# Low parts of the gated products moved from VectorE to GpSimd, with narrower waits at the block edge

### Which function is being tuned?

```python
x = x + (einsum(x, W0[cat]) + b0[cat])                 # layer 0, per batch row
x = x + (lora(x, A[lang], B[lang]) + emb[lang])        # layer 1, rank 16
# layer 2: an expert and a shared gated feed-forward, D = 512, FF = 2048
expert = (gelu(x @ Wi0[e]) * (x @ Wi1[e])) @ Wo[e]
shared = (gelu(x @ sWi0) * (x @ sWi1)) @ sWo
w = softmax(relu(concat(expert[:, 0], shared[:, 0]) @ g0) @ g1)
x = x + expert * w[0] + shared * w[1]
# layer 3: causal EMAs, gates, a projection and a layer norm over the features
...
out = einsum(soma * gate, Wout)
x = x + (out - mean) / sqrt(var + 1e-5) * gamma + beta
```

### Which lines change?

The four subtractions that make `p_lo` in each quad move from VectorE to GpSimd: tiles 0 and 2 ahead of the linear weights' low part (`up_rest(1, ...)`), tiles 1 and 3 behind it. GpSimd's long subtractions are cut to pieces of 512 columns. ScalarE's copy of the first product waits for one low part where it waited for four, and VectorE waits for all four ahead of its write to tile 3. The next block's first up weights are loaded and combined sooner. The differences of `combos` read z from PSUM, and the four layer norms of half 1 are put between the last of its subtractions; the first `up` of a block waits bank by bank for them, where it waited for all four at once. The gate's last small matmul and the first gate terms change place.

```diff
@@ sync, body: the first up weights of the next block
                 load_g0(0)
                 loads(GATE_AT, shared, QF)
                 loads(GATE_AT + 1, shared, QF)
+                loads(GATE_AT + 2, shared, QF)
                 sp.wait_ge(gate_term, blk * 2 * KT + KT)
                 load_g0(1)
-                loads(GATE_AT + 2, shared, QF)
+                if nxt:
+                    row1, j1 = row_of(blk + 1)
+                    expert1 = load_id(2, row1, 4)
+                    for s in range(2):
+                        sp.wait_ge(up_split, passes + PASSES - 1 + s)
+                        up_weight(s, bass.ds(expert1, 1), 0)
...
@@ gpsimd
             def up_rest(s, blk, q):
                 pool.wait_ge(up_hi_ready, blk * PASSES + 2 * q + s + 1)
-                pool.tensor_tensor(flat(w_lo[s])[:, 0:OPERANDS], raw[s][:, :, :].rearrange("p s n -> p (s n)"),
-                                   flat(w_hi[s])[:, 0:OPERANDS].bitcast(F32), ALU.subtract).then_inc(up_split, 1)
+                for at in (slice(0, 2), slice(2, 4), slice(4, 6), slice(6, 7)):
+                    cols = slice(at.start * PAIR, at.stop * PAIR)
+                    ins = pool.tensor_tensor(flat(w_lo[s])[:, cols], raw[s][:, at, :].rearrange("p s n -> p (s n)"),
+                                             flat(w_hi[s])[:, cols].bitcast(F32), ALU.subtract)
+                ins.then_inc(up_split, 1)
...
+            def low(blk, q, order, i):
+                pool.wait_ge(p_hi_ready, (blk * NQ + q) * 4 + order)
+                pool.tensor_tensor(p_lo[:, i, :], units[:, i, :], p_hi[:, i, :].bitcast(F32), ALU.subtract).then_inc(p_lo_ready, 1)
...
                     down_rest(blk, q, side)
                     if isinstance(q, int) and q == NQ - 1:
+                        for order, i in ((1, 0), (2, 2), (3, 1), (4, 3)):
+                            low(blk, q, order, i)
                         return
                     up_rest(0, blk, q + 1)
                     combine(1, blk, q + 1)
                     if isinstance(blk, int) and blk == 0 and 1 <= q <= 2 * PRE:
                         part_rest(q - 1)
+                    low(blk, q, 1, 0)
+                    low(blk, q, 2, 2)
                     up_rest(1, blk, q + 1)
+                    low(blk, q, 3, 1)
+                    low(blk, q, 4, 3)
...
                 quad(NQ - 1, 1)
+                if nxt:
+                    combine(0, blk + 1, 0)
+                    combine(1, blk + 1, 0)
                 for i in range(TT):
                     inverse_std(blk * (HV * TT) + i, i)
                 if nxt:
-                    pool.wait_ge(temp_done, blk * (HV * KT) + HV * KT)
-                    combine(0, blk + 1, 0)
                     up_rest(0, blk + 1, 0)
-                    combine(1, blk + 1, 0)
@@ tensor, up
+                def row_free(i):
+                    if not (isinstance(blk, int) and blk == 0):
+                        pe.wait_ge(scaled_ready, blk * (HV * TT) - TT + i)
                 pe.wait_ge(up_split, n + 1)
                 if first:
                     pe.wait_ge(z_ready, blk * (HV * KT) + HV * KT)
-                    if not (isinstance(blk, int) and blk == 0):
-                        pe.wait_ge(scaled_ready, blk * (HV * TT))
+                    pe.wait_ge(t_sum_ready, blk * 8 + 2)
+                    row_free(1)
...
                 product(X0, s, A11, lambda k: zed(k, 0))
                 if first:
+                    row_free(2)
...
                 product(X1, s, S2, lambda k: t_parts(T2, k))
                 if first:
+                    row_free(3)
...
                 product(X2, s, S3, lambda k: t_parts(T3, k))
+                if first:
+                    row_free(4)
                 product(X3, s, S1, lambda k: t_parts(T1, k))
@@ tensor, body: the gate, and the rows of half 1
-                down(blk, last, 1, 1, no_wait, start=False, tiles=((0, 2), (0, 3), (1, 0), (1, 1)))
+                down(blk, last, 1, 1, no_wait, start=False, tiles=((0, 2), (0, 3)))
                 pe.wait_ge(gate_norm, blk * 2 + 2)
                 pe.matmul(ps[:, GATE_W_BANK, 0:2], ones_row[:, :], gate_s[:, 6:8], start=True, stop=True).then_inc(gate_w_done, 1)
-                down(blk, last, 1, 1, no_wait, start=False, tiles=((1, 2), (1, 3)))
+                down(blk, last, 1, 1, no_wait, start=False, tiles=((1, 0), (1, 1), (1, 2), (1, 3)))
...
                             pe.wait_ge(z_ready, per_tile + (HV * KT + KT + (i + 1) % KT + 1))
+                            pe.wait_ge(t_sum_ready, blk * 8 + 8 + (2, 4, 7, 7)[i])
@@ scalar, copy_first
-                            act.wait_ge(p_lo_ready, (blk * NQ + q) * 4)
+                            act.wait_ge(p_lo_ready, (blk * NQ + q) * 4 - 3)
@@ vector, combos
-                def new(j, k, a, b, after=None):
+                def new(j, k, m, other, after=None):
...
-                    dve.tensor_tensor(t_sum(j, k), a, b, ALU.subtract).then_inc(t_sum_ready, 1)
+                    dve.scalar_tensor_tensor(t_sum(j, k), ps[:, Z_BANK + m, :], c_col[:, bass.ds(row, 1), m:m + 1].rearrange("p a k -> p (a k)"), other,
+                                             ALU.add, ALU.subtract).then_inc(t_sum_ready, 1)
...
-                rest(t_sum(T4, 0), t_parts(T4, 0))
-                for j, k in ((T2, 0), (T2, 1), (T3, 0), (T3, 1), (T4, 1)):
-                    rest(t_sum(j, k), t_parts(j, k))
-                for m in (2, 3):
-                    rest(z(m, 1), (tile(z_hi, m, 1), tile(z_lo, m, 1)))
+                low((T4, 0), (T2, 0), (T2, 1), (T3, 0), (T3, 1))
+                for i in range(2):
+                    norm(i)
+                low((T4, 1),)
+                norm(2)
+                z_low(2)
+                norm(3)
+                z_low(3)
@@ vector, sums
                     add(u3, X[2], u2, 3, 1)
+                    if s == 0 and not (isinstance(blk, int) and blk == 0 and isinstance(q, int) and q == 0):
+                        dve.wait_ge(p_lo_ready, at)
                     add((units[:, 3, :], other)[s], X[3], u3, 4, 2)
@@ vector, quad
                     sums(0, q)
+                    if gate:
+                        gate_terms(0)
...
                     sums(1, q)
-                    low(q, 1, 0)
-                    low(q, 2, 2)
                     for m in range(2):
                         emptied(ffn, 2 * q - 1, 1, m, first and ffn == 0)
-                    low(q, 3, 1)
                     for m in range(2, KT):
                         emptied(ffn, 2 * q - 1, 1, m, first and ffn == 0)
-                    low(q, 4, 3)
```

More of the change, by code:

```diff
@@ L380, in body @@
                     expert1 = load_id(2, row1, 4)
-                    for s in range(2):
-                        sp.wait_ge(up_split, passes + PASSES - 1 + s)
-                        up_weight(s, bass.ds(expert1, 1), 0)
                     sp.wait_ge(down_split, blk * NQ + NQ)
@@ L452, in up_rest @@
                 pool.wait_ge(up_hi_ready, blk * PASSES + 2 * q + s + 1)
-                pool.tensor_tensor(flat(w_lo[s])[:, 0:OPERANDS], raw[s][:, :, :].rearrange("p s n -> p (s n)"),
-                                   flat(w_hi[s])[:, 0:OPERANDS].bitcast(F32), ALU.subtract).then_inc(up_split, 1)
+                for at in (slice(0, 2), slice(2, 4), slice(4, 6), slice(6, 7)):
[3 more added lines that the diff above has]
+                ins.then_inc(up_split, 1)
             def down_rest(blk, q, side):
                 pool.wait_ge(down_hi_ready, blk * NQ + q + 1)
-                at = slice(2 * side, 2 * side + 2)
-                pool.tensor_tensor(w_lo[2][:, at, :], raw[2][:, :, :], w_hi[2][:, at, :].bitcast(F32), ALU.subtract).then_inc(down_split, 1)
+                for f in range(2):
+                    ins = pool.tensor_tensor(w_lo[2][:, 2 * side + f, :], raw[2][:, f, :], w_hi[2][:, 2 * side + f, :].bitcast(F32), ALU.subtract)
+                ins.then_inc(down_split, 1)
+            def low(blk, q, order, i):
+                pool.wait_ge(p_hi_ready, (blk * NQ + q) * 4 + order)
+                pool.tensor_tensor(p_lo[:, i, :], units[:, i, :], p_hi[:, i, :].bitcast(F32), ALU.subtract).then_inc(p_lo_ready, 1)
             def part_rest(n):
                 pool.wait_ge(part_hi, n + 1)
-                pool.tensor_tensor(part_raw, part_raw, part_hi_out, ALU.subtract).then_inc(part_split, 1)
+                for f in range(2):
+                    ins = pool.tensor_tensor(part_raw[:, f, :], part_raw[:, f, :], part_hi_out[:, f, :], ALU.subtract)
+                ins.then_inc(part_split, 1)
             def inverse_std(n, i):
@@ L1201, in x_lo, with combos, last_sum @@
                 dve.tensor_tensor(lo, xs(h), hi.bitcast(F32), ALU.subtract).then_inc(x_lo_ready, 1)
-            def combos(blk):
+            def combos(blk, norm=lambda i: None):
                 def z(m, h):
                     return tile(acc[:, 1], m, h)
-                def new(j, k, a, b, after=None):
```

(59 more changed lines are left out.)

### What does the profiler show before the change?

The page is one execution under the profiler, slowest core; times in us unless marked ns, Lnnn a source line. Parts: engine busy times, 40 slices in busy tenths (PEclk is TensorE's granted clock), DMA queues, the critical chain, the costliest instruction groups (busy, mean ns, idle before and its releaser), DMA issues. The chain is left out here.

```text
span 2670.6 us, 33393 instructions
## 1 busy us (share of the span) xinstructions
PE 2554.1 (96%) x11184; PEld 2088.0 (78%) x11184; DVE 1954.5 (73%) x2789; ACT 966.2 (36%) x1304; POOL 1169.8 (44%) x767
## 2 busy tenths in 40 slices
PE   6999999999899999999989999999998999999998
PEld 5788888877677888877767788887776788888786
DVE  7677777768767776776877776777777767777677
ACT  5333333343433333334343333332444333333342
POOL 3666665400365565530045555553005555564300
PEclk9999999999999999999989999999999999999999
DMA  5222322123111112121311111212221111121220
GB/s 173 95 95 101 115 98 71 71 87 135 47 56 48 47 55 70 48 100 74 127 45 52 50 53 55 71 39 103 103 95 48 56 56 55 47 69 46 102 83 32
DMA packets 66653, 198.37 MB, mean 74 GB/s; under 512 B 8118, under 2 KB 8630, under 8 KB 60150
## 3 DMA queue, kind: packets, MB, share of 16 engines
q1 hardware_dynamic: 66550, 197.12, 21.0%
HBM read 174.03 MB, written 23.07 MB: 74 GB/s over the span
## 5 line engine op out<-in xcount | busy, mean ns | idle before, releaser
L1305 DVE TENSOR_TENSOR act<-ps,act 128x512 f32<-128x512 f32 x576 | 389.8, 686 | 116.9 <-PE ps L525 96.9
L453 POOL TENSOR_TENSOR w_lo_b<-raw_b,w_hi_b 128x1792 fp32r<-128x1792 f32 x64 | 277.4, 4335 | 441.7 <-ACT w_hi_b L854 441.7
L523 PE MATMUL ps<-p_hi,w_lo_c 128*128 128x512 f32 x1024 | 400.0, 391 | 0.0
L525 PE MATMUL ps<-p_hi,w_hi_c 128*128 128x512 f32 x1024 | 398.8, 389 | 0.0
L524 PE MATMUL ps<-p_lo,w_hi_c 128*128 128x512 f32 x1024 | 398.8, 389 | 0.0
L957 ACT ACTIVATE p_hi<-units 128x512 fp32r<-128x512 f32 x256 | 160.3, 628 | 641.2 <-DVE units L1311 459.7
L523 PE MATMUL ps<-z_hi,w_lo_a 128*128 128x512 f32 x768 | 310.8, 405 | 77.3 <-DVE act L1540 30.7
L453 POOL TENSOR_TENSOR w_lo_a<-raw_a,w_hi_a 128x1792 fp32r<-128x1792 f32 x64 | 260.6, 4073 | 247.0 <-ACT w_hi_a L854 247.0
L1335 DVE TENSOR_TENSOR p_lo<-units,p_hi 128x512 fp32r<-128x512 f32 x256 | 339.4, 1347 | 26.5 <-ACT p_hi L957 20.2
L1342 DVE TENSOR_TENSOR acc<-ps,acc 128x512 f32<-128x512 f32 x480 | 303.6, 681 | 0.7
L524 PE MATMUL ps<-z_lo,w_hi_a 128*128 128x512 f32 x768 | 303.2, 395 | 0.0
(11 more groups left out here) (241 smaller groups left out, 5120.2 us busy)
## 6 DMA issues: line engine op xcount, KB each, us to landing
raw_a<-Wi_in SPq DMA_DIRECT2D x64, 512.0 KB, 3.3
raw_b<-Wi_in SPq DMA_DIRECT2D x64, 512.0 KB, 3.3
raw_c<-Wo_in SPq DMA_DIRECT2D x64, 512.0 KB, 3.6
wide<-g_in SPq DMA_DIRECT2D x8, 1024.0 KB, 5.8
w_hi_a<-pre_hi SPq DMA_DIRECT2D x8, 1024.0 KB, 4.8
w_lo_a<-pre_lo SPq DMA_DIRECT2D x8, 1024.0 KB, 7.6
w_hi_b<-pre_hi SPq DMA_DIRECT2D x8, 1024.0 KB, 4.8
w_lo_b<-pre_lo SPq DMA_DIRECT2D x8, 1024.0 KB, 7.0
```

Of the source, the lines that this page charges most:

```text
L453: pool.tensor_tensor(flat(w_lo[s])[:, 0:OPERANDS], raw[s][:, :, :].rearrange("p s n -> p (s n)"), flat(w_hi[s])[:, 0:OPERANDS].bitcast(F32 ...
L523: pe.matmul(dst, w[1], v[0], start=first, stop=False)
L525: return pe.matmul(dst, w[0], v[0], start=False, stop=last)
L1305: dve.tensor_tensor(dst, ps[:, bank, :], other, ALU.add).then_inc(sum_ready, 1)
```

### How long did it take before?

| what | value |
|---|---|
| median of 3 runs | 2672.15 us (2671.61 to 2672.56) |
| the profiled execution's own time | 2672.4 us |
| its span in the profile | 2670.6 us |
| TensorE (PE) busy | 2554.1 us, 96% |
| VectorE (DVE) busy | 1954.5 us, 73% |
| ScalarE (ACT) busy | 966.2 us, 36% |
| GpSimd (POOL) busy | 1169.8 us, 44% |
| mean granted TensorE clock | 0.986 |
| DMA | 198.37 MB, 74 GB/s |

### What was predicted before the run?

The prediction took TensorE to set the time, with gains only at the edges of the blocks: 28 + 28 + 4 = 60 us, 2672 - 60 = 2612 us, range 2600 to 2632 us.

### Did it help?

| | before | after |
|---|---|---|
| median, us | 2671.95 (2671.61 to 2672.56) | 2599.91 (2599.05 to 2600.74) |
| profiled execution, its own time / span, us | 2672.4 / 2670.6 | 2599.05 / 2597.2 |
| PE / DVE / ACT / POOL busy, us | 2554.1 / 1954.5 / 966.2 / 1169.8 | 2529.3 / 1658.9 / 967.4 / 1547.8 |
| mean granted clock | 0.986 | 0.995 |

Both medians are of four runs.

A forecast was written before the change was run, and what follows sets the result against it.

The forecast's parts named there:

- TensorE is never idle in a steady quad: Inside a steady quad: 111 matmuls in 25 us, so the 339 us of low parts taken off VectorE shorten nothing.
- small waits: Short waits on the copy of the first product, the gate's earlier matmul and the combos: some 4 us more won.
- The first gap: At three block edges the first product waits 10 us for all four layer norms: 3 x 9.5 = 28 us won.
- The second gap: In quad 1 of four blocks the first product's copy waits for four low parts: 4 x 7 = 28 us won.
- GpSimd has the time for the four low parts: On GpSimd, 1.24 us a low part, 5 us a quad: busy 23 of about 29 us, so it holds.
- The strongest way to the other side: GpSimd's chain late, VectorE's sums then TensorE wait: 1.3 us in 60 quads, 78 us lost, 2690 us; slower 0.04.

### Why was the prediction wrong?

The main cause of the 72 us is that ScalarE's copy of the first product, for which TensorE waits, came late in most quads: in quad 1 of each block by 5 us, in an ordinary quad by 0.3 us. Quads 0 to 2 gave 27.0 us and the quads behind them 26.1, of which some 9 go to the gate's terms, behind which VectorE's next sums came late. The second cause is that the first products of a block waited for all four layer norms, and the edges of the blocks gave 19.9 us. What cured the copy is not the move to GpSimd: with the low parts put back on VectorE and all else as changed the kernel took 2601.24 us against 2599.91, and TensorE's wait for the copy was 3.9 us against 4.0. It is two small things beside the move. GpSimd's subtractions of 1792 and 1024 columns, cut to pieces of at most 512, gave 38 us by themselves (2634.19 us); the copy's wait for one low part instead of four gave 19 us by itself (2653.6 us); both together with the move, and the block edge as before, gave 47 us (2624.33 us). The changes at the block edge alone, with the gate's terms one quad later, gave 35 us (2636.46 us), and 10 us of the 47 and the 35 overlap.

- **TensorE is never idle in a steady quad, so nothing is to be won there: wrong, and this is the step that failed.** The quads behind quad 2 gave 26.1 us, where the prediction had some 4 us for all small waits, the gate's order and the differences of z together. An ordinary quad took 30.25 us and takes 29.92, about 12 us over the 40 quads between quads 3 and 13; 5 us lie in quad 3, and 9 us in the quad behind the gate's first terms, where the changes at the block edge alone gave nearly as much. TensorE was shown busy for 249.98 of 250 us, since the modelled end of a matmul covers a short stall; but its weight load waited, and that was there to read in the trace of before (weight loads' waits from 830 to 1130 us: ten quads, 4.0 us, 0.4 us each):

```profile
PEld ps L523 <- ACT units L922: 4.0, 10, 0.4
```

- **The cut of GpSimd's subtractions had no term in the sum.** It gave 38 us by itself. The page of the kernel before had two signs of it: a low part on VectorE took 1347 ns in the mean (339.4 us for 256), a sum of the same size with one input in PSUM 686 ns, and the weight loads' idle time for the copy was 49.8 us over the span, where the wait of the matmuls themselves was 28.9 us:

```profile
L1305 DVE TENSOR_TENSOR act<-ps,act 128x512 f32<-128x512 f32 x576 | 389.8, 686 | 116.9 <-PE ps L525 96.9
...
L523 PEld LDWEIGHTS ps<-z_hi,w_lo_a 128*128 128x128 f32 x768 | 146.3, 190 | 132.8 <-ACT units L922 49.8
```

- **The first gap, TensorE's wait for the layer norms at three edges, 28 us: too much.** The edges gave 19.9 us. The wait for the norms fell as forecast, from 30.7 to 4.5 us, and the changes at the block edge alone won 26.4 us there. But TensorE's wait for a `z_lo` inside layer 3 grew from 6.4 to 8.7 us, and new waits of 2.5 us for GpSimd's first weight split came up. With the low parts back on VectorE the edges were 4.6 us shorter: there GpSimd has the next block's weights combined before layer 3 begins, and where it holds the low parts these combinations stand beside VectorE's first subtraction of layer 3 (1.21 us instead of 0.69), for which TensorE waits 5.1 us instead of 0.8 over the three edges.
- **The second gap, TensorE's wait for the copy in quad 1 of each block, 28 us: the size was right (27.0 us), the reason only in part, so the match is partly luck.** The prediction gave it all to the narrower wait. By itself that won 7.1 us in quads 0 to 2: TensorE then waited 3.55 us for VectorE's next sum, which stands behind the four low parts in program order. Cutting the subtractions alone won 13.3 us there. With both, the block edge as changed and the low parts on VectorE, it was 21.7 us; with the low parts on GpSimd as well, 27.0.
- **GpSimd has the time for the four low parts: right.** It was busy 1547.8 us, 24 us a quad where 23 were forecast, though a low part took 1.51 us in the mean and not 1.24. VectorE did wait for it ahead of its write to tile 3, 38.5 us in 15 times, but TensorE's waits for VectorE's sums in the quads stayed at 1.0 us.
- **The strongest way to the other side, GpSimd's low parts late in every quad, 2690 us: near a real case, by another link.** The prediction had VectorE's sums wait for them. With the copy waiting for all four low parts again it was ScalarE's copy that came late, TensorE waited 68.0 us in 60 times, and the kernel took 2686.6 us. That the two times are close is luck.
- **The sum.** Forecast 28 + 28 + 4 = 60 us; measured 19.9 at the edges + 27.0 in quads 0 to 2 + 26.1 behind them + 0.4. The direction was right and the range missed by 0.1 us on its low side. The first gap was 8 us too large and the small waits 22 us too small; the two errors partly cancel, so the near miss says little for the sum.
- **The clock.** TensorE's busy time fell by 24.8 us with the number of matmuls unchanged, and the mean granted clock rose from 0.986 to 0.995: TensorE worked less at 1.2 GHz behind gaps. Behind the gap of 5.4 us in quad 1 of the second block it started a matmul every 0.43 us from 752 to 757 us, where the usual distance is 0.23, and the window of 10 us showed a clock of 0.66; after the change the same work is in windows at 1.00.

### What carries over to other kernels?

An engine shown busy in all of a window need not be at its floor: count its instructions in equal windows, or the distance of a mark that repeats, and look at the weight loads' waits as well. A wait for the last of several results is worth narrowing to the one that is overwritten, but the next wait in program order then shows, so follow both. Before work is moved from one engine to the other, try the long instruction beside it in pieces: here short GpSimd instructions in place of long ones gave 38 us of the 72 by themselves, and the move, with these and the narrower wait in place, nothing measurable.

### What did the runs show of the hardware?

VectorE's subtraction with both inputs in SBUF took 0.68 us alone and 3.36 us beside GpSimd's 4.39 us subtraction: it began 1.6 us behind GpSimd's start and ended 0.6 us behind GpSimd's end (901.51 + 3.36 = 904.87 against 899.92 + 4.39 = 904.31). VectorE's sums with one input in PSUM stayed at 0.69 us in the mean in every run. With GpSimd's work in four pieces of at most 512 columns the same subtraction of VectorE was at 0.68 us again and GpSimd's four took 5.91 us, 4.49 us where no VectorE subtraction of this kind stood beside them. Over the span the mean of a low part on VectorE fell from 1347 to 785 ns by the cut alone. The Trainium skill, "SBUF — State Buffer", section "SBUF: two separate sides", says that a VectorE instruction with two SBUF inputs and a GpSimd instruction that reads SBUF take one port pair as an exclusive lock, held for the whole instruction by the one that starts first; this case's trace agrees, with the 3.36 us beside 0.68. In this kernel the length of GpSimd's instruction set the longest delay of VectorE, and it could be chosen.
